# Two cross-attention layers: the first layer's scores as one product per head pair over stacked rows

## The diff under test

- A head has 16 features, so a pair has 32 rows. Three copies of these rows are now stacked on 96 partitions: in `QS0` the high query, the low query and the high query again, in `KS0` the high, high and low keys. Rows 96 to 115 of `QS0` hold the negated maxima, the same rows of `KS0` the ones. One product over 128 rows gives the shifted scores of a pair.
- `QS0` is filled by transfers from SBUF to SBUF that SyncE issues: 30 of 64 KB for each half, three for each pair. The maxima are written once by ScalarE for pair 0 and repeated for the other pairs by three transfers. Their transpose is a product with the identity.
- The keys of all batches are stored at the start, right after they are made (`store_keys`), and read back per batch in stacked form into `KTS` by nine small loads that SyncE issues. GpSimd masks them in one operation into `KS0`; `KB0L` and its three blocks are gone, `KB0H` stays for the maxima.
- Room is made: `X1H`, `X1L` become the same memory as `XH`, `XL`, `P3S` lies in `PO1`, and the filling of `X1N` with ones moves from the start to the step `context_done`.
- The first loads are issued in three parts, the last after the first projections. The loads of the second layer (`load1`, `blocks1`) stand right after `final`, the step with the batch's last output.
- `attend0` has seven parts in place of five, and `START` and `STEADY` are put in a new order around them. `maxima1` waits for the three high key blocks only.

```diff
-ATTEND0 = ([("sT", 0), ("sT", 1), ("sT", 2), ("sT", 3)], [("sT", 4), ("sT", 5), ("pv", 0)],
-           [("sT", 6), ("sT", 7)], [("sT", 8), ("sT", 9), ("pv", 1)], [("pv", 2)])
+ATTEND0 = ([("sT", 0), ("sT", 1), ("sT", 2)], [("sT", 3), ("sT", 4)], [("pv", 0), ("sT", 5)], [("sT", 6), ("sT", 7)],
+           [("sT", 8), ("pv", 1)], [("sT", 9)], [("pv", 2)])
+
+
+SEG = [slice(0, 32), slice(32, 64), slice(64, 96)]
+SHIFT = slice(96, 96 + H0)
+SPREAD = [1, 3, 6, PAIRS0]
...
+STEADY = [("handover", 0, 1), ("load_x", 1, 0), ("load0", 1), ("project1", 0, 1, 0),
+          ("project1", 0, 1, 1), ("project1", 0, 1, 2), ("split0", 1, 0), ("blocks0", 1), ("naturals", 0, 1, 0),
+          ("maxima1", 0, 1, 1), ("maxima1", 0, 1, 2), ("maxima1", 0, 1, 3), ("project0", 1, 0, 0), ("shift1", 0, 1),
+          ("project0", 1, 0, 1), ("scores1", 0, 1, 0), ("scores1", 0, 1, 1), ("project0", 1, 0, 2),
+          ("maxima0", 1, 0, 2), ("channel_maxima", 0, 0), ("maxima0", 1, 0, 3), ("values1", 0, 1),
+          ("shift0", 1, 0), ("reciprocals1", 0, 1), ("channel_maxima", 0, 1), ("channel_maxima", 0, 2),
+          ("normalize1", 0, 1), ("split_o1", 0, 1), ("channel_maxima", 0, 3), ("channel_maxima", 0, 4),
+          ("attend0", 1, 0, 0), ("output1", 0, 1, 0),
+          ("attend0", 1, 0, 1), ("channel_maxima", 0, 5), ("attend0", 1, 0, 2), ("output1", 0, 1, 1),
+          ("attend0", 1, 0, 3), ("channel_maxima", 0, 6), ("output1", 0, 1, 2),
+          ("channel_maxima", 0, 7), ("attend0", 1, 0, 4), ("channel_maxima", 0, 8), ("channel_maxima", 0, 9),
+          ("attend0", 1, 0, 5), ("channel_maxima", 0, 10), ("channel_maxima", 0, 11), ("split0", 1, 1),
+          ("attend0", 1, 0, 6), ("channel_shift", 0), ("reciprocals0", 1, 0), ("normalize0", 1, 0),
+          ("channel_values", 0, 0), ("split_o0", 1, 0), ("channel_values", 0, 1), ("channel_values", 0, 2),
+          ("output0", 1, 0, 0), ("output0", 1, 0, 1), ("channel_values", 0, 3), ("channel_values", 0, 4),
+          ("output0", 1, 0, 2), ("project0", 1, 1, 0), ("channel_values", 0, 5), ("project0", 1, 1, 1),
+          ("channel_values", 0, 6), ("channel_values", 0, 7), ("project0", 1, 1, 2), ("split1", 1, 0),
...
+LOADS_OF = LOADS[0:6], LOADS[6:8], LOADS[8:]
...
-        ones0, ones1 = loaded("ones0_sb", "ones0", [P, PAIRS0, P]), loaded("ones1_sb", "ones1", [P, PAIRS1, P])
+
+        KS0 = loaded("KS0_sb", "ones0", [P, PAIRS0, P])
+        ones1 = loaded("ones1_sb", "ones1", [P, PAIRS1, P])
...
-        KT0 = sb("KT0", [P, 2, 3, NK])
-        KB0H, KB0L = sb("KB0H_sb", [P, H0, NK], F32R), sb("KB0L_sb", [P, H0, NK], F32R)
+        nmaxT1 = sb("nmaxT1", [P, HALF], F32R)
+
+        KT0, KTS = sb("KT0", [P, 3, NK]), sb("KTS", [96, PAIRS0, NK])
+        mKS = sb("mKS", [96, 2])
+        KB0H = sb("KB0H_sb", [P, H0, NK], F32R)
+        QS0 = sb("QS0", [P, PAIRS0, HALF], F32R)
...
-        X1H, X1L = sb("X1H", [P, 3, HALF], F32R), sb("X1L", [P, 2, HALF], F32R)
+        X1H, X1L = XH, XL
...
-            def load_first():
-                for group, names in LOADS:
+            def load_first(part):
+                for group, names in LOADS_OF[part]:
...
+            def store_keys():
+                sp.wait_ge(fill_read, KEY_FILLS)
+                for part in range(2):
+                    sp.dma_start(scr["KT"][0, :, part], kT[0][part][:].bitcast(F32)).then_inc(keys_stored, 16)
+
+            def load0(b):
+                if isinstance(b, int) and b == 0:
+                    sp.wait_ge(keys_stored, 2 * 16)
+                else:
+                    R0.wait_before(sp, b, 0)
+                    sp.dma_start(KT0[:], keys_of(b, 0)[:, 0]).then_inc(pack0_here, 16)
+                    sp.dma_start(V0[:], scratch("V0", b)).then_inc(pack0_here, 16)
+                for seg, part in zip(SEG, (0, 0, 1)):
+                    k = keys_of(b, 0)[:, part].rearrange("(j i) t k -> i t j k", j=GROUP)
+                    for t in range(3):
+                        n = len(pairs_of(t))
+                        sp.dma_start(KTS[seg, GROUP * t:GROUP * t + n], k[:, t, 0:n]).then_inc(pack0_here, 16)
+
+            def project0(b, s, t):
+
+                R0.wait_read(sp, b, "q", s, t)
+                for j, p in enumerate(pairs_of(t)):
+                    r = slice(32 * j, 32 * j + 32)
+                    lo = q0L[r, t] if t < 2 else q0H[64 + 32 * j:96 + 32 * j, t]
+                    for seg, x in zip(SEG, (q0H[r, t], lo, q0H[r, t])):
+                        sp.dma_start(QS0[seg, p].bitcast(F32), x.bitcast(F32)).then_inc(stack_here, 16)
+
+            def shift0(b, s):
+                R0.wait_read(sp, b, "maxT", s)
+                for here_, i, j in zip(shift_here, SPREAD, SPREAD[1:]):
+                    sp.dma_start(QS0[SHIFT, i:j].bitcast(F32),
+                                 QS0[SHIFT, 0].bitcast(F32).unsqueeze(1).to_broadcast([H0, j - i, HALF]))\
+                        .then_inc(here_, 16)
...
             def store_context():
                 sp.wait_ge(fill_read, 2 * KEY_FILLS + 1)
-                for layer in range(2):
-                    for part in range(2):
-                        for b in range(B):
-                            sp.dma_start(scr["KT"][b, layer, :, part], kT[layer][part][:, :, b].bitcast(F32))\
-                                .then_inc(stored, 16)
+                for part in range(2):
+                    sp.dma_start(scr["KT"][1, :, part], kT[1][part][:].bitcast(F32)).then_inc(stored, 16)
...
-            def load0(b):
-
-                R0.wait_before(pool, b, 0)
-                pool.dma_start(KT0[:], keys_of(b, 0)).then_inc(pack0_here, 16)
-                pool.dma_start(V0[:], scratch("V0", b)).then_inc(pack0_here, 16)
...
+                    pool.wait_ge(cleared_values, 1)
+                    for i, seg in enumerate(SEG):
+                        nc.gpsimd.tensor_copy(mKS[seg], mKB0[seg, 2 * i:2 * i + 2]).then_inc(mask_ready, 1)
+                        pool.wait_ge(mask_ready, i + 1)
+                    hi = kT[0][0][:, 0].bitcast(F32)
                 else:
-                    pool.wait_ge(pack0_here, b * 32)
-                    hi, lo = KT0[:, 0], KT0[:, 1]
-                build(blocks0_ready, b, key_blocks(KB0H, hi, mKB0, tiles0) + key_blocks(KB0L, lo, mKB0, tiles0))
+                    hi = KT0
+                    pool.wait_ge(pack0_here, b * 16 * 11 + 9 * 16)
+                for i, (dst, x, y) in enumerate(key_blocks(KB0H, hi, mKB0, tiles0)):
+                    nc.gpsimd.tensor_tensor(dst, x, y, ALU.mult).then_inc(blocks0_ready, 1)
+                    pool.wait_ge(blocks0_ready, b * 4 + (i + 1))
+                if isinstance(b, int) and b == 0:
+                    pool.wait_ge(pack0_here, 9 * 16)
+                nc.gpsimd.tensor_tensor(KS0[0:96].rearrange("r p (h k) -> r p h k", h=2),
+                                        KTS[:].unsqueeze(2).to_broadcast([96, PAIRS0, 2, NK]),
+                                        mKS[:].unsqueeze(1).unsqueeze(3).to_broadcast([96, PAIRS0, 2, NK]), ALU.mult)\
+                    .then_inc(blocks0_ready, 1)
+                pool.wait_ge(blocks0_ready, b * 4 + 4)
...
-                    nc.scalar.copy(ones0[:], home["ones0"][:]).then_inc(tables_ready, 1)
+                    nc.scalar.copy(KS0[96:P], home["ones0"][96:P]).then_inc(tables_ready, 1)
...
-                R0.read(nc.scalar.copy(nmaxT0[0:H0], R0.bank("maxT", s)[0:H0]), "maxT", s)
+                R0.read(nc.scalar.copy(QS0[SHIFT, 0], R0.bank("maxT", s)[SHIFT]), "maxT", s)
...
-                    if not (isinstance(b, int) and b == 0):
-                        pe.wait_ge(pack0_here, b * 32)
-                    pe.wait_ge(blocks0_ready, b * 6 + 6)
+                    pe.wait_ge(blocks0_ready, b * 4 + 3)
...
-                    last = nc.tensor.transpose(R0.bank("maxT", s)[0:H0, P * qt:P * qt + P], nmax0[:, qt], ident[:])
+                    last = nc.tensor.matmul(R0.bank("maxT", s)[SHIFT, P * qt:P * qt + P], nmax0[:, qt], ident[:],
+                                            start=True, stop=True)
...
+                    pe.wait_ge(stack_here, (u * 3 * PAIRS0 + 3 * PAIRS0) * 16)
+                    pe.wait_ge(blocks0_ready, b * 4 + 4)
...
-                    t = p // GROUP
-                    kh = KB0H[:, 2 * p:2 * p + 2].rearrange("p h k -> p (h k)")
-                    kl = KB0L[:, 2 * p:2 * p + 2].rearrange("p h k -> p (h k)")
-
-                    parts = ([(kh, q0H[:, t]), (kh, q0L[:, t]), (kl, q0H[:, t])] if t < 2 else
-                             [(kh, q0H[:, t]), (kl, q0H[:, t])])
-                    products(R0, b, ("sT", s, p), P, parts + [(ones0[:, p], nmaxT0[:])])
+                    if p in SPREAD:
+                        pe.wait_ge(shift_here[SPREAD.index(p)], u * 16 + 16)
+                    products(R0, b, ("sT", s, p), P, [(KS0[:, p], QS0[:, p])])
...
-                    pe.wait_ge(blocks1_ready, b * 7 + 7)
+                    pe.wait_ge(blocks1_ready, b * 7 + 3)
...
```

(88 more changed lines are left out.)

## The computation

```python
q = (x @ Wq).reshape(B, Sq, 20, 16).transpose(0, 2, 1, 3)      # layer 0
k = (ctx @ Wk).reshape(B, 64, 20, 16).transpose(0, 2, 1, 3)
v = (ctx @ Wv).reshape(B, 64, 20, 16).transpose(0, 2, 1, 3)
probs = softmax(einsum('bhqd,bhkd->bhqk', q, k) / sqrt(16))
x = einsum('bhqk,bhkd->bhqd', probs, v) @ Wo + bo + x

# layer 1: 8 heads of 40; 60 keys, and 4 tokens "ca" that go another way
hs = mha(x @ Wq1, enc @ Wk1, enc @ Wv1)
ca_q1 = einsum('btc,th->bch', ca, Wq_ca)[:, indices, :]        # 192 channels
ca_q2 = mha(ca_q1, x, x) @ Wq1                                 # channel attention
out = (hs + mha(ca_q2, ca @ Wk_ca, ca @ Wv_ca)) @ Wout + b_out + x
```

## Baseline

| | |
|---|---|
| time, median of 3 (lowest to highest) | 764.3 us (763.45 to 766.62) |
| the profiled execution | 765.18 us, span 763.3 us |
| granted TensorE clock, mean of the span | 0.942 |
| TensorE matmul (PE) busy | 678.1 us, 89% |
| TensorE weight load (PEld) | 470.8 us, 62% |
| VectorE (DVE) | 342.7 us, 45% |
| ScalarE (ACT) | 271.6 us, 36% |
| GpSimd (POOL) | 96.6 us, 13% |
| PE busy from 166 to 300 us, from 720 to 763 us | 123.47 of 134 us, 31.26 of 43.3 us |
| granted clock in the same stretches | 0.95, 0.78 |

### Profiler output for the unedited kernel

How to read it: one execution, slowest core, us unless ns; L and a number is a source line. 1 busy time by engine, 2 the same in 40 slices (tenths; PEclk the granted TensorE clock), 3 DMA queues, 4 the chain that set the end, 5 groups by cost and what they waited for, 6 DMA issues and landing times.

```text
span 763.3 us, 11000 instructions
## 1 busy us (share of the span) xinstructions
PE 678.1 (89%) x4150; PEld 470.8 (62%) x4150; DVE 342.7 (45%) x606; ACT 271.6 (36%) x512; POOL 96.6 (13%) x89
## 2 busy tenths in 40 slices
PE   3998899999999898899999898899999898888795
PEld 2765666766656666575656666575657566565363
DVE  5624551737543424436543424346552434345603
ACT  1223334343145342342244343432244343332061
POOL 5502300230010011050010002050010003000000
PEclk9889899999989999999989999999989999998787
DMA  8743110010000031010000031010000030000002
GB/s 240 188 105 123 50 52 1 20 52 2 1 1 1 0 111 52 21 52 1 1 2 0 1 110 52 20 53 1 1 1 1 1 110 11 1 11 1 0 1 69
DMA packets 22445, 29.04 MB, mean 38 GB/s; under 512 B 10979, under 2 KB 14227, under 8 KB 22400
## 3 DMA queue, kind: packets, MB, share of 16 engines
q1 hardware_dynamic: 20816, 22.57, 10.5%
q0 software_dynamic: 1584, 5.80, 2.3%
HBM read 17.16 MB, written 9.60 MB: 35 GB/s over the span
## 4 chain that ended last, share of the span: by engine, by line
issue 50%; PE 27%; DVE 10%; POOL 8%; ACT 2%; DMA 2%; POOLq 0%; SPq 0%; DVEq 0%; ACTq 0%
PE bank L1045 18%; PE bank L991 2%; POOL XL L539 2%; PE bank L1273 2%; DVE cmax L926 1%; DMA loaded_Wq<-in_Wq 1%; POOL CAS_sb L506 1%; POOL KB0L_sb L506 1%; POOL KB0H_sb L506 1%; DVE nmax L883 1%; POOL XH L542 1%; DVE PO L902 1%; DVE o L846 1%; DVE nmax L817 1%; PE bank L1121 1%
## 5 line engine op out<-in xcount | busy, mean ns | idle before, releaser
L608 ACT ACTIVATE P<-bank 128x512 f32<-128x512 f32 x80 | 45.7, 596 | 114.4 <-PE bank L1126 80.7
L680 ACT ACTIVATE PO<-bank 128x384 f32<-128x384 f32 x128 | 54.5, 497 | 47.8 <-PE bank L1045 47.5
L926 DVE TENSOR_REDUCE cmax<-bank 128x1 f32<-128x512 f32 x96 | 59.6, 680 | 24.5 <-PE bank L1045 24.5
L1273 PE MATMUL bank<-PO,X1N_sb 128*64 128x192 f32 x512 | 58.3, 368 | 0.0
L817 DVE TENSOR_REDUCE nmax<-bank 128x8 f32<-128x512 f32 x64 | 40.4, 685 | 23.6 <-PE bank L1045 23.5
L1273 PEld LDWEIGHTS bank<-PO,X1N_sb 128*64 128x64 f32 x512 | 36.2, 151 | 16.6 <-issue 9.8
L1045 PE MATMUL bank<-nmaxT,ones_sb 128*128 128x512 f32 x112 | 45.4, 405 | 0.0
L1045 PE MATMUL bank<-GS_sb,CAS_sb 96*128 96x512 f32 x96 | 37.7, 465 | 5.2 <-DVE cmax L926 4.2
L863 DVE SCALAR_TENSOR_TENSOR X_sb<-bank,bo_sb,X_sb 128x512 f32<-128x512 f32 x24 | 17.8, 749 | 53.9 <-PE bank L1045 53.9
L1045 PE MATMUL bank<-CAS_sb,GS_sb 97*128 97x384 f32 x128 | 39.1, 408 | 3.0 <-DMA CAS_sb<-cmaxT 2.3
L1045 PE MATMUL bank<-PO,V_sb 128*128 128x512 f32 x80 | 37.2, 606 | 3.8 <-ACT PO L651 2.1
(11 more groups left out here) (171 smaller groups left out, 1341.5 us busy)
## 6 DMA issues: line engine op xcount, KB each, us to landing
X_sb<-in_xT POOLq DMA_DIRECT2D x6, 768.0 KB, 4.9
out_T<-x1T SPq DMA_DIRECT2D x8, 512.0 KB, 2.9
X_sb<-in_xT SPq DMA_DIRECT2D x2, 768.0 KB, 10.5
scratch_V<-early_V SPq DMA_DIRECT2D x1, 1280.0 KB, 6.8
V_sb<-scratch_V SPq DMA_DIRECT2D x4, 320.0 KB, 3.4
GS_sb<-q1H SPq DMA_DIRECT2D x16, 64.0 KB, 2.0
out_T<-x1T SPq DMA_DIRECT2D x8, 128.0 KB, 2.9
KT<-scratch_KT SPq DMA_DIRECT2D x4, 192.0 KB, 2.7
```

The costliest lines, as they stand in the source:

```text
L608: R0.read(nc.scalar.activation(P0[:, i % SLOTS], R0.bank("sT", s, i)[:], ACT.Exp, scale=SCALE0), "sT", s, i)
L680: R1.read(nc.scalar.activation(PCA[:, n % CSLOTS], R1.bank("csT", p, kt)[:, 0:PC], ACT.Exp, scale=SCALE1), "csT", p, kt)
L926: R1.read(nc.vector.tensor_reduce(cmax2[:, m, s:s + 1], R1.bank("cmax", m, s)[:], axis=AX.X, op=ALU.max), "cmax", m, s)
L1273: last = nc.tensor.matmul(sums1[64 * i:64 * i + 64, 0:C], X1N[:, kt, head:head + 64], PCA[:, n % CSLOTS, C * i:C * i + C], start=(kt == 0) ...
```

## Timing with the edit

Change in run time: +3.4%.

The changed kernel takes 790.07 us (median of 4 runs, 788.64 to 792.44) against 763.88 us before: the ratio is 1.034, with a 95% interval of 1.030 to 1.038. It is slower, where 697 us were forecast. One of the 4 runs with the loads behind the maxima (781.25 us) and one of the 10 with the mended start (772.24 us), both among the experiments, lie over 1.5% above their kernel's fastest; without them the medians are 773.1 and 765.8 us.

The account below looks back on a forecast made before the run. The prediction took the tensor engine to bound the kernel, busy 678.1 us of a 763.3 us span. It summed 764.3 - 92 (products) + 20 (exponential waits) + 5 (start) to about 697 us, 80% range 681 to 722 us.

Parts of the forecast that it names:

- 92 us of tensor work gone: First layer's scores on TensorE: one product per head pair, 80 of 304 products stay; about 92 us go.
- 20 us back in waits for the exponential: First layer's attention: pairs fed no faster than about 0.6 us by ScalarE; 2 to 3 us a half, about 20 us.
- the start, put at 5 us: Start of the kernel: the keys' round trip through memory and later weight loads add 5 us.
- The stacking transfers were rightly judged mostly hidden: Between projection and attention: 30 transfers a half, about 15 us to issue on SyncE, expected mostly hidden behind other work.
- The strongest adverse case of the prediction: Before each attention: stack issue at 2 us a transfer, 60 us a half; kernel near 950 us; slower at all: 0.04.

## Afterwards

### Why the prediction was wrong

**Main cause.** The kernel is slower because what was built around the single product costs twice what the product gives. With a single product per pair in the old kernel, and besides that only the exponential's scale changed, it took 737.4 us against 764.5: 27 us less. The prediction's two terms for this part, 92 us of tensor work gone and 20 us back in waits for the exponential, make 72. The frame, that is the stacking, the shared buffers, the new start and the new order, then turned 737 us into 790: 53 us, where the prediction had 5. So 45 us of the miss of 93 lie in the gain and 48 in the cost. Of the 53 us, 24 are two places at the start where urgent small transfers stood behind others on SyncE's queue. With both moved (the mended start), the kernel takes 766.3 us, the time of before (ratio 1.001, 0.998 to 1.004).

**The first step that failed: the term of 92 us.** The prediction multiplied 224 removed products by the mean of their rows, about 0.41 us. That mean is the length of one record, and records of successive products overlap. The timeline of the kernel before shows it (start us, length):

```profile
378.09 0.40 PE L1045 MATMUL bank<-q0H,KB0H_sb 128*128 128x512 f32 x1
378.32 0.40 PE L1045 MATMUL bank<-q0L,KB0H_sb 128*128 128x512 f32 x1
378.55 0.40 PE L1045 MATMUL bank<-q0H,KB0L_sb 128*128 128x512 f32 x1
```

Each product is about 0.40 us long, but the next one starts 0.23 us later. At that spacing, 224 products are 52 us, 40 us less than the term. The page of the profile had the warning: the busy times of all matmul groups of before add up to 851 us, TensorE's own busy time is 678.1. A group's busy time is a union within the group, and where groups alternate, each counts the overlap again. The Trainium skill says why in "TensorE: Matmul & The Clock Gate", section "Step-by-step: what each phase is for": the drain of one product overlaps the next, so a stream costs less than the latency of one. The trace agrees (0.23 against 0.40 us); the spacing of 216 ns for 512 columns in that section of the Trainium skill is a little under the 230 ns seen here. A product that stands alone pays more: at full clock the median distance from a stacked one to the next start is 0.33 us, as here (their mean length of 499 ns also holds 20 of the 80 that ran at 1.2 GHz):

```profile
403.67 0.63 PE L1105 MATMUL bank<-GS_sb,CAS_sb 96*128 96x512 f32 x2
404.14 0.40 PE L1105 MATMUL bank<-QS,KS_sb 128*128 128x512 f32 x1
404.47 1.06 PE L1178 MATMUL bank<-P,V_sb 128*32 128x512 f32 x8
```

**Why 52 us became 27.** In the single-product run TensorE's idle time rose from 85 to 94 us, and the time at 1.2 GHz (from the mean clock and the span) from 88 to 132 us. Laying the clock's record over the products' intervals, TensorE was busy in 74 us of it before and in 106 us with the single product; at that level about half of the difference, 16 us by this estimate, is lost work. 52 less 16 less 9 is 27. In the last batch the two cancelled: 154.3 us before, 154.7 with the single product, the granted clock down from 0.91 to 0.87. That the removal lowers the clock is measured; that the short waits do it is only inferred from their coming together in these runs, and no run held the clock fixed. The same page of the Trainium skill, section "A second HAM failure mode: psum-queue depth-cycling", describes short pauses between groups of products that take the clock down and cost throughput. These traces agree with it in part: waits for banks appear (7.2 us for the exponential ahead of score products, where the kernel before had none), but the longest half-clock stretch of a steady batch, 13.6 us from 269.6 us on, begins right behind a wait of 2.07 us for a block that GpSimd makes. The prediction had 20 us of waits for the exponential, of which TensorE's idle time shows at most 9, and no term for the clock.

**The second step that failed: the start, put at 5 us.** The stretch up to the first channel result holds the loads, the keys and the first layer of batch 0. It grew from 229.5 to 254.6 us although products were removed there too; with the single product in the old kernel it took 213.2 us, so the frame costs 41 us there, of the 50 that the two traces differ by in all. The prediction had named the keys' way through memory and later weight loads there, not the order of transfers on SyncE's queue, and more than half of the 41 us are two waits of that kind. The three transfers that repeat the first maxima were issued behind 1.2 MB of loads for the second layer, and TensorE idled 19.1 us. With the loads issued behind them the kernel took 774.7 us, 15 less. One of the loads, 388 KB in 97 rows, moved packet by packet from 49.6 to 65.65 us; 162 of the repeats' 180 rows had passed by 57.7 us, and the last 18 began to move at 65.66. Then the loads of the second layer's keys stood behind the second half's 30 stacking transfers, which take SyncE 19 us to issue (0.59 us each in the middle); TensorE idled 7.6 us. With the key loads first, 8 us more went. The Trainium skill's page "DMA: Bandwidth & Descriptors", section "Queues, rings and completion order", states that a queue's descriptors are consumed in ring order on each DMA engine; the last 18 rows, which follow that load's last packet at once, agree.

**The stacking transfers were rightly judged mostly hidden, but for the start.** With 27 of the 30 stacking transfers of each half left out, the kernel with the mended start took 757.6 us against 766.3: about 9 us of 766. The 8 us of the keys that waited behind them come on top, in the changed kernel. The strongest adverse case of the prediction, issues of 2 us each before every attention, did not come; the median issue was 0.59 us, and the kernel is slower by other roads.

**The steady batches broke even.** The two batches in the middle, counted from one channel result to the next, took 174.5 and 174.0 us before, 173.7 and 172.7 after. The product's gain of 5 to 6 us a batch is there, and the frame takes most of it back (168.5 and 169.1 us with the single product in the old kernel): with the old number of products in the new frame a batch took 180.3 and 181.5 us. Part of this is TensorE waiting for VectorE's channel maxima, 5.6 us in all before and 12.9 after, 9.6 of these at one place of each batch (timeline of the changed kernel):

```profile
210.10 1.24 DVE L963 TENSOR_TENSOR PO<-PO,bank 128x384 f32<-128x384 f32 x2
...
212.29 1.65 PE L1105 MATMUL bank<-GS_sb,CAS_sb 96*128 96x512 f32 x3
...
213.64 1.90 DVE L973 TENSOR_TENSOR q1L<-PO,q1H 128x512 fp32r<-128x512 f32 x3 [0.69 <-ACT q1H L726]
215.45 2.48 DVE L987 TENSOR_REDUCE cmax<-bank 128x1 f32<-128x512 f32 x4
...
216.19 0.80 PE L1105 MATMUL bank<-GS_sb,CAS_sb 96*128 96x512 f32 x1 [2.25 <-DVE cmax L987]
...
216.79 1.53 PE L1105 MATMUL bank<-QS,KS_sb 128*128 128x512 f32 x3
```

Channel maxima 3 and 4 now stand right behind the normalization and the split of layer 1's output. VectorE (DVE) is in those until 215.45 us, then reads the banks, and TensorE idles 2.25 us ahead of the product at 216.19. Going back to the old order of the steady batches and the old five parts of attention didn't mend it: 770.3 us against 766.3, with 4.6 us of waits for channel maxima but 10.1 us for the repeated maxima and 4.8 us for the split buffer. So neither the order alone nor the transfers alone is the frame's cost in the steady batches: in the new order TensorE waits for VectorE, in the old one for transfers and the shared buffer.

**What stays open.** The kernel with the mended start is still 29 us above the single product in the old kernel (23 in the two profiled executions: 14 in the first stretch, 5 in the two steady batches, 3 in the last batch). 9 of the 29 are the transfers, and about 4 are busy time of the transposes of the maxima that became plain products, if all of it is on the path. How much the new order of the first loads, the keys' way through memory or the shared buffer have each wasn't tried. What the granted clock would do with the same waits and more filler wasn't tried either.

### What to carry to other kernels

Price removed matmuls by the distance between starts in the timeline, not by a row's mean or busy time, and check that the groups' sum fits the engine's total. Then ask what the clock and the waits give back: here about 16 of 52 us of removed tensor work went to time at 1.2 GHz. Small transfers that a busy engine waits for go ahead of bulk loads on their queue, above all of a load that moves its packets one by one; two moves in the step list were worth 24 us, nearly as much as the whole gain of the idea.

### What the hardware showed that was not expected

- Removing evenly spread tensor work lowered TensorE's granted clock: 0.942 before, 0.91 with a single product in the old kernel, 0.892 in the changed one; time at 1.2 GHz went from 88 to 132 and 170 us.
- Transfers of 64 KB from SBUF to SBUF, 32 rows of 2 KB, held SyncE's queue 0.59 us each (median) and landed in 2.0 us; leaving out 216 of the 240 in a run gained about 1%.
- Three transfers of 80 to 160 KB, each issued in 0.8 us (median of the kernel's 24), took 5.5 us together to issue behind the loads and kept TensorE waiting 19.1 us.
- A load of 388 KB in 97 rows of 4 KB moved its packets one after another, at 26 GB/s, for 16 us, and a tenth of the rows of the transfers issued behind it waited for its end; the other rows did not.
